# Stage boundaries of a four-layer kernel: chunk means inside the causal projections, scan tiles loaded during the Mamba projections, causal stacks loaded after the last token loads

## What was changed

The tiles of the scan that have to be there at its start (`ScanTiles`) are allocated on the other side of the SBUF, over both Mamba stages. The weights of the scan, its diagonal of D and the negated exponential of A_log are loaded and made in the projection stage, and dt, u, xc and the first two of four chunks of B and C of batch 0 are loaded while its later batches are projected. The diagonal moves from VectorE to ScalarE.

The stage of the chunk means is gone. Its weights are loaded and its masks are made in the chunk attention's stage, and its computation is done at the head of `stage_causal_in`, around the turns of that stage's weights. The weights' and the first tokens' loads of `stage_causal_in` are issued ahead of the store of the context.

The first stacks of the causal attention are loaded after the stores of the seventh batch's x and xn (groups 0 and 1) and after the last stores (groups 2 and 3).

```diff
-        w_loaded, made, ident_made = (c.sem(n) for n in ("w_loaded", "made", "ident_made"))
+        w_loaded, made = c.sem("w_loaded"), c.sem("made")
         x_loaded, xc_stored, z_stored, dt_stored, u_stored, bc_stored, low_stored = (
             c.sem(n) for n in ("x_loaded", "xc_stored", "z_stored", "dt_stored", "u_stored", "bc_stored", "low_stored"))
...
@@ -519,12 +520,20 @@
                 step(1, 0, None, None, 1, True)
                 step(2, 1, 0, None, 0, True)
...
-                step(NB - 2, NB - 3, NB - 4, NB - 5, 0, True)
-                step(NB - 1, NB - 2, NB - 3, NB - 4, 1)
+                step(4, 3, 2, 1, 0, True)
+                for stored in (dt_stored, u_stored):
+                    sp.wait_ge(stored, 2 * DMA)
+                early.load_channels(sp, 0, early.DT_U, 0, early.du_loaded)
+                step(5, 4, 3, 2, 1, True)
+                sp.wait_ge(xc_stored, 5 * DMA)
+                sp.wait_ge(bc_stored, 4 * DMA)
+                early.load_channels(sp, 0, early.XC, 0, early.xz_loaded)
+                early.load_b(sp, 0, 0)
+                step(6, 5, 4, 3, 0, True)
+                early.load_c(sp, 0, 0)
+                early.load_b(sp, 0, 1)
+                step(7, 6, 5, 4, 1)
+                early.load_c(sp, 0, 1)
                 step(None, NB - 1, NB - 2, NB - 3, 0)
                 step(None, None, NB - 1, NB - 2, 1)
                 step(None, None, None, NB - 1, 0)
@@ -589,6 +598,7 @@
                         act.activation(one_more[:, :, :], one_more[:, :, :], ACT.Ln).then_inc(sp_ln, 1)
 
                 skewed(act, step)
+                early.act(act)
 
             @block.vector
             def _(dve):
...
+class ScanTiles:
+
+
+    DT_U, XC, Z = (0, 1), (2,), (3,)
+    EARLY_CHUNKS = 2
+
+    def __init__(self, c, weights, channels_in, bc_in):
+        self.weights, self.channels_in, self.bc_in = weights, channels_in, bc_in
+        self.ident = c.sb("ident", [P, P])
...
+        self.a_neg = c.sb("a_neg", [P, MT, DS])
+        self.skip = c.sb("skip", [P, MT])
...
+        self.channels = [[c.sb(f"{n}0", [P, MT, T])] for n in ("dt", "u", "xc")] + [[]]
+    def load_weights(self, sp):
+        w = self.weights
+        sp.dma_start(self.a_neg[:, :, :], w["A_log"].rearrange("(m p) s -> p m s", p=P)).then_inc(self.a_loaded, DMA)
+        sp.dma_start(self.skip[:, :], column(w["D"], MT)).then_inc(self.w_loaded, DMA)
+        sp.dma_start(self.b1[:, :], column(w["b1"], FT0)).then_inc(self.w_loaded, DMA)
+        for dst, src in (
+            (self.w_out[:, :, :], w["W_out"].rearrange("(k p) n -> p k n", p=P)),
+            (self.v1[:, :], w["V1"]),
+            (self.u2[:, :, :], w["U2"].rearrange("(k p) n -> p k n", p=P)),
+            (self.v2b[0:R0, :], w["V2"]),
+            (self.v2b[R0:R0 + 1, :], w["b2"].rearrange("(a n) -> a n", a=1)),
+        ):
+            sp.dma_start(dst, src).then_inc(self.w_loaded, DMA)
+
+    def load_channels(self, sp, b, names, slot, loaded):
+        for n in names:
+            sp.dma_start(self.channels[n][slot][:, :, :], self.channels_in[n][b].rearrange("p (m t) -> p m t", m=MT)).then_inc(
+                loaded[slot], DMA)
+
+    def load_b(self, sp, b, k):
+        rows = self.bc_in[b, k * CHUNK:(k + 1) * CHUNK, :]
+        sp.dma_start(self.b_all[k][:, :, :], rows.partition_broadcast(P)).then_inc(self.b_loaded[k], DMA)
+
+    def load_c(self, sp, b, k):
+        rows = self.bc_in[b, DS + k * CHUNK:DS + (k + 1) * CHUNK, :]
+        sp.dma_start(self.c_all[k][:, :, :], rows.partition_broadcast(P)).then_inc(self.c_loaded[k], DMA)
+
+    def act(self, act):
+        act.wait_ge(self.w_loaded, self.W_LOADS * DMA)
+        for m in range(MT):
+            act.mul(self.skip_diag[:, m], self.ident[:, :], self.skip[:, m:m + 1]).then_inc(self.skip_made, 1)
+        act.wait_ge(self.a_loaded, DMA)
+        act.activation(self.a_neg[:, :, :], self.a_neg[:, :, :], ACT.Exp).then_inc(self.a_made, 1)
+        act.wait_ge(self.a_made, 1)
+        act.mul(self.a_neg[:, :, :], self.a_neg[:, :, :], -1.0).then_inc(self.a_made, 1)
+
+
+def stage_mamba(nc, w_in, w, x_in, xc, z, dt, u, bc, low, x_out):
+    with Chip(nc, "scan", "right") as c:
+        early = ScanTiles(c, w, (dt, u, xc, z), bc)
+        stage_mamba_in(nc, w_in, early, x_in, xc, z, dt, u, bc, low)
+        stage_mamba_scan(nc, early, x_in, low, x_out)
+
+
...
                             sp.wait_ge(y_summed, b * STEPS + STEPS - DS + (k + 1) * CHUNK)
-                            load_chunk(b + 1, k)
-
-                sp.dma_start(a_neg[:, :, :], w["A_log"].rearrange("(m p) s -> p m s", p=P)).then_inc(a_loaded, DMA)
-                load_channels(0, 0, dt_u, du_loaded)
-                with nc.allow_non_contiguous_dma(reason="short vectors, once"):
-                    sp.dma_start(skip[:, :], column(w["D"], MT)).then_inc(w_loaded, DMA)
-                    sp.dma_start(b1[:, :], column(w["b1"], FT0)).then_inc(w_loaded, DMA)
-                load_chunk(0, 0)
-                load_channels(0, 0, xc_z, xz_loaded)
-                for dst, src in (
-                    (w_out[:, :, :], w["W_out"].rearrange("(k p) n -> p k n", p=P)),
-                    (v1[:, :], w["V1"]),
-                    (u2[:, :, :], w["U2"].rearrange("(k p) n -> p k n", p=P)),
-                    (v2b[0:R0, :], w["V2"]),
-                    (v2b[R0:R0 + 1, :], w["b2"].rearrange("(a n) -> a n", a=1)),
-                ):
-                    sp.dma_start(dst, src).then_inc(w_loaded, DMA)
-                for k in range(1, NCHUNK):
-                    load_chunk(0, k)
+                            early.load_b(sp, b + 1, k)
+                            early.load_c(sp, b + 1, k)
+
+                for k in range(early.EARLY_CHUNKS, NCHUNK):
+                    early.load_b(sp, 0, k)
+                    early.load_c(sp, 0, k)
+                early.load_channels(sp, 0, early.Z, 0, xz_loaded)
                 load_low(0)
                 alternate(sp, batch)
                 sp.wait_ge(x_stored, (NB - 1) * DMA)
...
-                beside_scan(dve, scan, make_skip, finish, nothing)
+                beside_scan(dve, scan, nothing, finish, nothing)
 
             @block.tensor
             def _(pe):
-                pe.wait_ge(made, 1 + MT)
+                pe.wait_ge(made, 1)
+                pe.wait_ge(skip_made, MT)
                 pe.wait_ge(ident_made, 2)
 
                 def hid(b, f):
...
@@ -1064,7 +1104,7 @@
                         if m == 0:
                             pe.wait_ge(xz_loaded[slot], loads_before(b, slot) + 2 * DMA)
                         wait_past(pe, y_gated, b * MT + m - 1)
-                        pe.matmul(ps[:, Y_BANK + m % 2], skip_diag[:, m], xc[:, slot, m], start=True, stop=False)
+                        pe.matmul(ps[:, Y_BANK + m % 2], skip_diag[:, m], xc[slot][:, m], start=True, stop=False)
                     if on_pool(n):
...
@@ -1539,12 +1579,17 @@
                     sp.wait_ge(pv_done, b * NG + g + 3)
                     attention.load_v(sp, v_in, b + 1, g)
 
+                chunk_means.load_weights(sp)
                 with sp.Fori(0, NB - 1) as b:
                     load_next_qk(b, 0)
                     for g in range(1, NG):
                         load_next_qk(b, g)
                         load_next_v(b, g - 1)
                     load_next_v(b, NG - 1)
+
+            @block.gpsimd
+            def _(pool):
+                chunk_means.pool(pool)
 
             @block.scalar
             def _(act):
...
-def stage_chunk_means(nc, w, means_in, out):
-
-    with Chip(nc, "means") as c:
...
+class ChunkMeans:
+
...
+    def load_weights(self, sp):
+        for dst, name in ((self.wq, "Wq_g"), (self.wk, "Wk_g"), (self.wv, "Wv_g"), (self.wo, "Wo_g")):
+            sp.dma_start(dst[:, :, :], self.weights[name].rearrange("(k p) n -> p k n", p=P)).then_inc(self.loaded, DMA)
+
+    def load_means(self, sp):
+        sp.dma_start(self.x[:, :], self.means_in).then_inc(self.x_loaded, DMA)
+
+    def store_context(self, sp):
+        sp.wait_ge(self.dve_done, 9)
+        sp.dma_start(self.out, self.y[:, :]).then_inc(self.stored, DMA)
+        sp.wait_ge(self.stored, DMA)
+
+    def pool(self, pool):
+        make_identity(pool, self.ident, self.ident_made)
+        step = in_turn(pool, self.made)
+
+        def select(tile, fill, base, pattern, per_row):
+            step(pool.affine_select(out=tile, in_=tile, compare_op=ALU.is_ge, fill=fill, base=base, pattern=pattern,
+                                    channel_multiplier=per_row))
+
+        step(pool.memset(self.head_rows[:, :, :, :], 1.0))
+        select(self.head_rows[:, :, :, :], 0.0, 0, [[P, DT], [-HD, NH], [0, self.ROWS]], 1)
+        select(self.head_rows[:, :, :, :], 0.0, HD - 1, [[-P, DT], [HD, NH], [0, self.ROWS]], -1)
+        step(pool.memset(self.apart[:, :, :], 0.0))
+        select(self.apart[:, :, :], self.MASKED, 0, [[-NC, NB], [0, NC]], 1)
```

(88 more changed lines are left out.)

327 lines of the change are left out of this document (138 added, 189 removed).

## What the kernel has to compute

```python
# layer 0: Mamba; D_INNER 512, 16 states, 4 taps
xi, z = split(xn @ W_in)
xc = silu(causal_conv(xi) + conv_b)
dt_r, B, C = split(xc @ W_x, [64, 80])
dt = softplus(dt_r @ W_dt + b_dt)
h = exp(dt * -exp(A_log)) * h + dt * B * xc     # a scan over 512 tokens
y = (sum_s h * C + xc * D) * silu(z)
s = y @ W_out

# layer 1: attention in chunks of 64 tokens, then over the means of the chunks
chunks = mha_residual(x.reshape(B, 8, 64, D), Wq_l, Wk_l, Wv_l, Wo_l)
global_ctx = mha_residual(chunks.mean(axis=2), Wq_g, Wk_g, Wv_g, Wo_g)   # 8 means a batch
s = chunks + global_ctx[:, :, None, :]

# layer 2: causal attention of 16 heads of 16 channels; its input is x + s * g of layer 1
```

## The kernel as it stood

| | |
|---|---|
| time, median of 3 runs | 4029.27 us (4028.17 to 4030.89) |
| profiled execution: time, span | 4033.94 us, 4032.2 us |
| PE, DVE, ACT, POOL busy | 83%, 79%, 57%, 41% |
| drive of two states, POOL L914 | 2351 ns, x256 |
| scan step, DVE L997, in place | 1216 ns, x352 |
| product by C, DVE L975 | 670 ns, x352 |
| start of the scan stage: its first DMA issue | 291.18 us |
| issues of `causal_in_w_rows`, `wg` and `wo_cols` | from 1779.23 to 1790.48 us; TensorE first turns weights at 1792.21 us |
| issues of the 14 loads of two groups of first stacks | 1899.83 to 1906.29 us, and 1929.37 to 1935.83 us |
| last three batches of the causal projections: store of x issued | 1906.34, 1935.88, 1953.93 us |
| last store issued, first work of the causal attention | 1987.24, 1994.37 us |

### Profiler output for the unedited kernel

The page is one execution under the profiler, slowest core; times in us unless marked ns, Lnnn a source line. Parts: engine busy times, 40 slices in busy tenths (PEclk is TensorE's granted clock), DMA queues, the critical chain, the costliest instruction groups (busy, mean ns, idle before and its releaser), DMA issues. The chain is left out here.

```text
span 4032.2 us, 57054 instructions
## 1 busy us (share of the span) xinstructions
PE 3348.7 (83%) x16610; PEld 1749.8 (43%) x16610; DVE 3173.7 (79%) x5119; ACT 2281.8 (57%) x2721; POOL 1648.9 (41%) x775
## 2 busy tenths in 40 slices
PE   6857888989979997848799999799985997777776
PEld 3422333333337775625333333599984551112111
DVE  6868999999978887826589886477775667888887
ACT  4755666666652326714266666222212657999998
POOL 0008998989971110022100000000014336889996
PEclk9878999999989998968799999899997997788888
DMA  3443333333213346827622332211113462434442
GB/s 108 167 162 148 137 136 137 137 137 137 101 53 110 109 136 171 197 80 247 203 59 75 73 78 55 78 44 51 42 53 108 139 182 76 122 116 121 123 120 89
DMA packets 294390, 465.44 MB, mean 115 GB/s; under 512 B 40711, under 2 KB 237960, under 8 KB 273790
## 3 DMA queue, kind: packets, MB, share of 16 engines
q1 hardware_dynamic: 249838, 412.98, 32.2%
q10 hardware_dynamic: 44432, 51.10, 4.7%
HBM read 322.44 MB, written 141.33 MB: 115 GB/s over the span
## 5 line engine op out<-in xcount | busy, mean ns | idle before, releaser
L1072 PE MATMUL mamba_psum<-mamba_hc,mamba_ident 128*128 128x512 f32 x1024 | 545.9, 642 | 90.1 <-DVE mamba_hc L975 73.3
L914 POOL TENSOR_TENSOR mamba_drive<-mamba_u,mamba_b_all 128x1024 f32<-128x1024 f32 x256 | 597.6, 2351 | 21.4 <-DMA mamba_b_all<-bc 21.4
L3411 POOL TENSOR_TENSOR distance_dist<-distance_dist,distance_least_all 128x2048 f32<-128x2048 f32 x124 | 559.0, 4541 | 78.5 <-DMA distance_least_all<-distance_least_rows 78.5
L962 ACT ACTIVATE mamba_psum<-mamba_dt,mamba_a_neg 128x512 f32<-128x512 f32 x512 | 334.5, 683 | 290.6 <-DVE mamba_hc L975 283.5
L997 DVE TENSOR_TENSOR_SCAN mamba_psum<-mamba_psum,mamba_drive 128x512 f32<-128x512 f32 x352 | 414.8, 1216 | 44.0 <-POOL mamba_drive L914 29.2
L2886 POOL TENSOR_TENSOR scatter_out<-scatter_out,scatter_s 128x512 f32<-128x512 f32 x16 | 28.0, 1756 | 1030.4 <-ACT scatter_out L2902 1016.1
L2476 DVE TENSOR_REDUCE causal_row_max<-causal_psum 128x1 f32<-128x512 f32 x512 | 333.2, 683 | 75.9 <-PE causal_psum L2546 66.3
L1072 PEld LDWEIGHTS mamba_psum<-mamba_hc,mamba_ident 128*128 128x128 f32 x1024 | 175.1, 194 | 415.1 <-DVE mamba_hc L975 241.4
L2435 ACT ACTIVATE causal_probs<-causal_psum 128x1024 f32<-128x1024 f32 x256 | 250.8, 1021 | 123.9 <-PE causal_psum L2569 123.7
L3587 PE MATMUL distance_psum<-distance_shared_k_stacks,distance_shared_q_stacks 102*128 102x512 bf16 x512 | 208.8, 504 | 113.6 <-DVE distance_least L3505 57.3
L3505 DVE TENSOR_REDUCE distance_least<-distance_psum 128x2 f32<-128x1024 f32 x256 | 294.5, 1215 | 9.2 <-PE distance_psum L3587 8.6
(11 more groups left out here) (455 smaller groups left out, 7958.0 us busy)
## 6 DMA issues: line engine op xcount, KB each, us to landing
mamba_b_all<-bc SPq DMA_DIRECT2D x32, 1024.0 KB, 4.8
mamba_c_all<-bc SPq DMA_DIRECT2D x32, 1024.0 KB, 6.7
distance_least_all<-distance_least_rows SPq DMA_DIRECT2D x32, 1024.0 KB, 4.7
choice_w<-L_ffn_w SPq DMA_DIRECT2D x16, 1024.0 KB, 5.2
z<-mamba_in_z SPq DMA_DIRECT2D x8, 1024.0 KB
xc<-mamba_in_xc SPq DMA_DIRECT2D x8, 1024.0 KB, 3.9
dt<-mamba_in_dt SPq DMA_DIRECT2D x8, 1024.0 KB, 4.0
u<-mamba_in_u SPq DMA_DIRECT2D x8, 1024.0 KB, 4.3
```

The source lines that it names most:

```text
L914: pool.tensor_tensor(drive[:, n % DRIVES:n % DRIVES + 2], u[:, slot, m].unsqueeze(1).broadcast_to([P, 2, T]), b_all[:, s:s + 2], ALU.mult) ...
L962: act.activation(ps[:, DECAY_BANK + n % RING], dt[:, slot, m], ACT.Exp, scale=a_neg[:, m, s:s + 1]).then_inc(decay_ready, 1)
L1072: pe.matmul(ps[:, Y_BANK + m % 2], ident[:, :], hc[:, n % PRODUCTS], start=False, stop=(s == DS - 1)).then_inc(y_summed, 1)
L3411: pool.tensor_tensor(dist[:, g % 2, kt], dist[:, g % 2, kt], least_all[:, g % 2], ALU.subtract).then_inc(shifted, 1)
```

## Timing with the edit

The edit saved 1.5% of the run time.

The changed kernel took 3966.66 us, the median of 4 runs (3960.53 to 3972.20), against 4028.72 us (4025.20 to 4030.89, 4 runs) before: a ratio of 0.9846, with a 95% interval of 0.9833 to 0.9858. That is 62 us less, where 57 us were forecast, and the time lies 5 us under the forecast of 3972 us, inside its range of 3955 to 3990.

The account below looks back on a forecast made before the run. The kernel was taken as stages behind barriers, each bound by what it waits for first, so idle time removed there comes off the end: 25 + 21 + 11 = 57 us off 4029.3 gives about 3972 us, range 3955 to 3990.

Parts of the forecast that it names:

- the term of the chunk means: From the means' load to the first causal sum: weight loads go, causal loads and turns overlap the chain, removing about 21 us.
- The scan's start: Start of the scan stage: ninth scan at about 306 instead of 332.56, about 26 us removed, 25 after a deduction.
- The 1 us that the forecast took off: Deduction from the scan's 26 us for later stores and loads in the projections: 1 us.
- some friction: Unsized allowance in the chunk means' gain, named beside the total of about 21 us.
- The first stacks: Last causal projection batches: two sums behind early stack loads stop waiting, 20.5 us go, net 11 us.
- Given back: Stack issues ahead of the seventh batch's part stores (about 5 us) and between last store and barrier (about 4 us).
- The reason given: Two causal sums stand behind early stack loads, waiting 12.13 and 12.19 us where the one before waits 1.90.
- The way to 4040 us: Strongest opposing case: held stores and the means' chain waiting at ScalarE cost 68 us against 57; slower was given 0.01.
- The early loads: Opposing case, projections: seven early scan loads hold the sync queue before stores, 6 us in each of the last four batches.
- The held stores: Opposing case, causal projections: stack loads at the end hold stores that single buffers wait for, 15 us twice.
- the 14 us that were put on that wait: Opposing case, chunk means: the chain waits some 14 us at ScalarE behind the weight turns.

## Afterwards

### Why the prediction was right

The kernel went from 4028.7 to 3966.7 us, 62 us less, because three stretches in which engines stood idle at a stage's start or behind a queue got shorter: 24.6 us at the start of the scan, 23.1 us around the chunk means, 8.9 us in the last batches of the causal projections. Busy time stayed the same (VectorE 3173.7 and 3172.7 us, TensorE 3348.7 and 3344.4 us). The forecast, 3972 us out of 3955 to 3990, was made of 25, 21 and 11 us for these three. In the first profile of each kernel the three together came out right to 1 us (56.6 against 57), and that is partly luck: the second was 2.1 us too small and the third 2.1 us too large. By the medians of all profiles with the changed kernel's code the three are 24.8, 24.0 and 10.9 us, 59.7 together, so the term of the chunk means is the one that was mis-sized, by 2 to 3 us. The 5 us beyond the three are 3.5 in the distance attention, which no line of the change touches, and 1.8 in the Mamba projections and the chunk stages, to which it only adds work.

**The scan's start.** The prediction took idle time after the barrier for time on the path, put the first scan one drive after the start and the ninth eight steady steps later, at about 306. It began at 305.34 (332.56 before), so this mechanism was right. The 1 us that the forecast took off for stores and loads in the projections was not needed, since that stage ended 0.5 us earlier; it stood in by chance for another loss, some 2 us, which the prediction had not seen: TensorE's first matmul waited for z until 305.87, as z and xc counted on one semaphore and z was loaded last. With the two apart it started at 291.91, and the scan stage fell from 868.4 to 866.0 us. With the loads alone put back behind the barrier the stage took 881.0 us, so the data were worth 12.6 us and the weights and the diagonal 12.0. The prediction did not split these. The 6.07 us in which VectorE made the diagonal would have been a wrong price: put back on VectorE, it took 4.87 us and cost 3.2, as it filled a wait of 1.80 us.

**The chunk means.** Forecast was that about 4 us of weight loads would go and that the causal stage's own loads and weight turns would come under the chain, with 6.5 us left of the 23.1 behind the context's store. That makes 20.6 us, so the 21 of the forecast left no room for the "some friction" that it names. The overlap is the main part, as forecast: with the computation alone put in a block of its own again, the stretch took 54.3 us instead of 40.1 and the kernel 3983.6 us; against the median of 39.2 us of eight profiles the overlap was worth 15 us, and the rest 8.9. By the rows of the two profiles the weights gave 4.5 us and the overlap behind the store 17.5, since 5.65 us were left there. Left out was one thing that the diff shows: k's copy no longer waits for the projections of q and v, which gave 3.5 us at the head of the chain (with the old wait put back, k was copied 8.7 us behind the means' load instead of 5.2). The friction came to 2.5 us: two products on VectorE took 4.08 us instead of 2.36, since GpSimd now made its constants beside them, and the eight matmuls of the scores behind them 6.54 instead of 5.75. The weights' turns in the middle of the chain cost it nothing that the rows show: the exponential began 0.03 us behind VectorE's subtraction in both kernels. Together that is 23.0 of the measured 23.1 us.

**The first stacks.** The two waits of 12.13 and 12.19 us for tokens fell to 2.14 and 1.91, 20.3 us against the forecast 20.5. Given back were a cast that waited 12.30 instead of 8.1 us for the stores ahead of it (4.2 us, forecast 5) and 10.9 instead of 7.1 us between the last store's issue and the attention (3.8 us, forecast 4). By these rows 12 us remain. The stretch of the first profile shows 8.9, but the same code took 184.4 to 190.0 us in nine profiles, and by their median of 185.9 the change is worth 10.9. With the stacks alone put back the stretch was 196.8 us again and the kernel took 3977.8 us, 11 us more. The reason given, that the loads and their wait stood ahead of the next tokens in the sync queue, is shown for the waits and only in part for the time: with the same loads in the same batches but behind the token loads no sum waited over 3.2 us, yet the stretch took 192.8 us, as the part stores were late instead and the casts waited 5.41 and 5.97 us for them. So against where the changed kernel has them, a set of first stacks costs about 5.5 us in a full batch ahead of the token loads and about 3.5 us behind them, the second from one run. It costs least where the queue is idle: behind the seventh batch's stores and in the attention's stage the stretch took 181.7 us. The distance stage loads its stacks the old way and pays nothing for it: its stores of the gate follow each other at 25.8 to 25.9 us with and without a set in between (3143.32, 3169.24, 3195.04, 3220.97). Its tokens are loaded two batches ahead, which is the likely reason; no run tried it.

**What was not forecast.** The chunk stages took 1.3 us less and the distance attention 3.5 us less (698.3 against 701.8 us). For the first, 547.5 to 552.0 us were seen in profiles of the same code. The second is open: from the first store of v in the distance stage to the end, all thirteen profiles of kernels that carry the change or part of it show 886.4 to 887.4 us, and the one profile of the kernel before 891.1 us, with the same instructions, and a difference that grows in small steps; whether that belongs to the kernel or to that one profile was not tried.

**The other side.** The way to 4040 us was a sync queue that holds stores back and a chain that waits at ScalarE. The early loads cost the Mamba projections nothing that shows (290.8 against 291.3 us; 289.5 to 292.0 in all profiles with the change). The held stores were real but small, 4 us. At ScalarE the exponential of the means came 0.66 us behind ScalarE's last copy of the turns, as it waited for VectorE anyway: of the 14 us that were put on that wait nothing came.

### What to carry to other kernels

Price a stage's start by the rows behind its barrier: how long the first engine of the steady loop sits idle, and at which step the loop reaches its pace; data there at the barrier win that difference, here 27 us of a stretch of 41. When loads move, look at what now comes last on each semaphore they share: one that counts two tiles makes the reader of the first wait for the second. Loads of no urgency belong where the queue is idle, behind the last stores or over the barrier, since in a full batch they can hold back either the next loads or the stores that free a buffer. Terms that are each off by 2 us can add up to a sum that is right to 1 us, so check them one by one.

### What the runs showed of the hardware

Two products on VectorE (128x1024, float32) took 2.36 us alone, 4.08 us when GpSimd's select of 4x2048 bf16 ran in the middle of them, and that select 2.16 us instead of 1.92; with GpSimd held back until they were done both had their short times. In that run both met again later in the chain. A subtraction on VectorE (64x1024) was running when a select began: it took its usual 1.22 us, and the select 2.52 instead of 1.91. Then a multiplication of the same shape began while a select ran, and it took 2.19 us instead of 1.22. So in these rows the one that comes second is longer by about what is left of the first. A sum along rows on VectorE, which has one input, took its usual 1.21 us beside a select. The four operations that make the diagonal on VectorE (128x128) go the same way beside GpSimd's products: one took 0.27 us with GpSimd idle, the others 1.16 to 2.37 us, each ending 0.08 or 0.09 us behind one of those products.

A memset of GpSimd's beside the products did no harm: with the means' weights loaded late the products ran from 1721.49 beside a memset of 1.80 us from 1721.59 and took 2.36 us. The Trainium skill, GPSIMD Engine Reference, Specifications, says that GpSimd shares its SBUF interfaces with VectorE and contends with VectorE's instructions that have two SBUF inputs. The products have two, and by the rows above the trace agrees for a select, which reads. A memset only writes; the sentence makes no such difference, and the trace does.

The same eight matmuls of the means' scores took 3.81 to 6.62 us in different profiles, and their time goes with the granted clock in them: 3.81 us at 0.94, 4.06 at 0.89, 4.98 at 0.72, 5.75 at 0.63, 6.54 at 0.55. The mean granted clock of the means' stretch was 0.59 in the changed kernel and 0.57 in the kernel before, so for the most part the lower of the two levels (1.2 GHz), with TensorE busy for 25.4 of 40.1 us and 24.6 of 63.2 us.
